# Transposing the normalised activations of the feed-forward part by DMA instead of by TensorE

**Profiler page.** One profiled execution on the slowest core, in us unless ns is written; L12 is line 12 of the kernel. 1 busy time (PEld: TensorE's weight loads), 2 busy tenths in 40 slices (PEclk: granted clock), 3 DMA queues, 4 the chain that ended last, 5 costly groups with the idle time before them and its releaser, 6 DMA issues.

```text
span 2244.8 us, 30635 instructions; the slowest of 8 cores (2229.7 to 2244.8 us)
## 1 busy us (share of the span) xinstructions
PE 2106.5 (94%) x10233; PEld 987.4 (44%) x10392; DVE 1104.4 (49%) x1613; ACT 1326.0 (59%) x1468; POOL 97.4 (4%) x160
## 2 busy tenths in 40 slices
PE   4889989999899888999999999999898899999998
PEld 2444435555444343444444444444343344444443
DVE  4655143455646858444444334432255664763326
ACT  3643664444435577887786666665565586674531
POOL 1000000000000001000000100101001100000000
PEclk9999999999999999999999999999999999999999
DMA  8768699879866179999999999998878788657746
GB/s 281 222 221 270 194 241 255 223 209 212 214 151 203 59 264 326 320 343 333 337 340 339 332 330 326 323 325 293 291 266 278 260 282 293 226 191 258 265 157 225
DMA packets 97590, 588.05 MB, mean 262 GB/s; under 512 B 11229, under 2 KB 11485, under 8 KB 37022
## 3 DMA queue, kind: packets, MB, share of 16 engines
q1 hardware_dynamic: 67182, 474.78, 63.1%
q0 software_dynamic: 18160, 89.27, 15.9%
q10 hardware_dynamic: 12096, 22.03, 3.1%
HBM read 572.53 MB, written 47.19 MB: 276 GB/s over the span
## 4 chain that ended last, share of the span: by engine, by line
PE 65%; DMA 15%; DVE 9%; issue 6%; ACT 5%; DVEq 0%; SPq 0%; ACTq 0%; another core or an unknown queue 0%; POOLq 0%
PE ps L1082 23%; PE ps L1090 17%; DMA wfb<-wut 7%; PE ps L847 4%; PE ps L868 4%; DMA wfb<-wdt 3%; PE ps L952 2%; PE ps L813 2%; PE ps L788 2%; PE ps L825 2%; DMA tern_d<-wfb 1%; PE ps L738 1%; PE ps L1012 1%; DMA tq<-tern_gu 1%; DMA wq_s<-wq 1%
## 5 line engine op out<-in xcount | busy, mean ns | idle before, releaser
L1082 PE MATMUL ps<-xq,tq 128*128 128x512 bf16 x4009 | 907.3, 382 | 16.9 <-DMA tq<-tern_gu 6.2
L1082 PEld LDWEIGHTS ps<-xq,tq 128*128 128x128 fp8e4 x4096 | 401.6, 98 | 505.3 <-issue 34.0
L1892 ACT ACTIVATE wfb<-wfb,small 128x2048 int8<-128x2048 f32 x224 | 445.3, 1998 | 123.8 <-PE ps L1090 63.6
L1090 PE MATMUL ps<-tq,P 128*128 128x512 fp8e4 x2048 | 449.6, 380 | 2.3 <-DVE P L1649 2.3
L1693 ACT ACTIVATE wfb<-wfb 128x2048 f32<-128x2048 f32 x173 | 329.8, 1906 | 121.2 <-DMA wfb<-wut 62.6
L1431 DVE TENSOR_SCALAR tq<-wfb 128x2048 fp8e4<-128x2048 int8 x208 | 254.1, 1223 | 217.8 <-ACT wfb L1892 164.0
L1090 PEld LDWEIGHTS ps<-tq,P 128*128 128x128 bf16 x2048 | 200.4, 98 | 245.3 <-issue 6.2
L1649 DVE SCALAR_TENSOR_TENSOR P<-ps,small,P 128x512 f16<-128x512 f32 x128 | 96.0, 751 | 280.0 <-PE ps L1082 275.7
L1938 ACT ACTIVATE P<-ps 128x512 f16<-128x512 f32 x128 | 71.9, 592 | 144.9 <-PE ps L1021 129.0
L1626 DVE TENSOR_TENSOR P<-P,sig_scr 128x512 f16<-128x512 f16 x128 | 53.5, 418 | 149.2 <-ACT sig_scr L2010 149.2
L868 PE MATMUL ps<-xT,wg_s 128*128 128x512 bf16 x501 | 120.6, 393 | 0.6
(11 more groups left out here) (189 smaller groups left out, 1751.4 us busy)
## 6 DMA issues: line engine op xcount, KB each, us to landing
wfb<-wdt SPq DMA_DIRECT2D x160, 1024.0 KB, 8.1
wfb<-wgt SPq DMA_DIRECT2D x128, 1024.0 KB, 10.2
wfb<-wut SPq DMA_DIRECT2D x128, 1024.0 KB, 12.1
hid<-P POOLq DMA_DIRECT2D x32, 512.0 KB, 11.9
P<-hid POOLq DMA_DIRECT2D x16, 1024.0 KB, 8.8
tern_gu<-tq POOLq DMA_DIRECT2D x52, 256.0 KB, 8.1
tq<-tern_gu ACTq DMA_DIRECT2D x52, 256.0 KB, 7.8
xin<-x_pre SPq DMA_DIRECT2D x8, 1024.0 KB, 8.3
```

What stands on the lines that cost most here:

```text
L1082: mm = t.matmul(out=ps[k % 4][:, 0:512], lhsT=tq[e.slot][:, j, :], rhs=xq[g][:, j, :], start=(j == 0), stop=(j == 15))
L1090: mm = t.matmul(out=ps[bank][:, 0:512], lhsT=XQ_DST[2 + g][k4][:, kk * 512 + tok * 128: kk * 512 + tok * 128 + 128], rhs=w[:, kk * 512:(kk ...
L1892: s.activation(out=w.bitcast(I8T)[:, 0:D], in_=w, func=AF.Copy, scale=is_col[:, m:m + 1]).then_inc(s_wsc, 1)
```

**Old kernel.**

- time, median of 3: 2246.37 us (2239.81 to 2250.93)
- profiled execution, span of the slowest core: 2244.8 us (cores 2229.7 to 2244.8 us)
- TensorE matmul busy: 2106.5 us, 94%
- TensorE weight loads: 987.4 us, 44% (beside the matmuls)
- VectorE busy: 1104.4 us, 49%
- ScalarE busy: 1326.0 us, 59%
- moved by DMA: 588.05 MB, mean 262 GB/s
- chain that ended last: PE 65%, DMA 15%, DVE 9%, issue 6%, ACT 5%

**Task.**

```python
def fwht(x): ...   # Walsh-Hadamard transform along the last axis, times 1/sqrt(n)
def act_quant(x):
    scale = 127.0 / jnp.clip(jnp.max(jnp.abs(x), axis=-1, keepdims=True), EPS)
    return jnp.clip(jnp.round(x * scale), -128.0, 127.0) / scale
def weight_quant(w):
    scale = jnp.clip(jnp.mean(jnp.abs(w)), EPS)
    return jnp.clip(jnp.round(w / scale), -1.0, 1.0) * scale
def h_bitlinear(x, w):
    return jnp.einsum('bsh,oh->bso', act_quant(fwht(x)), weight_quant(w))
def ffn(h, w_gate, w_up, w_down):
    return h_bitlinear(silu(h_bitlinear(h, w_gate)) * h_bitlinear(h, w_up), w_down)

x = x + _layernorm(attention(_layernorm(x)))
x = x + _layernorm(ffn(_layernorm(x), w_gate, w_up, w_down))
```

**Change tried.** The transposes of TensorE and the copies of ScalarE go. In their place ScalarE's queue issues, for each chunk, one DMA that transposes `xh[c]` from SBUF into the same part of `P2[1]`, at the step where the copies stood. The first Hadamard product of a group waits until all four chunks of the group have landed. The PSUM banks that the transposes used in turn with the Hadamard products are counted anew, and two semaphores of the first loads become one.

```diff
--- before.py
+++ after.py
@@ -352,10 +352,10 @@
 
 
 XF = [
-    Transform(0, 4, 4, -13, lambda t: 9.0, lambda t: 9.0, (8, 0, 0, 0, 0, 0),
+    Transform(0, 4, 4, -13, lambda t: 9.0, lambda t: 9.0, (0, 0, 0, 0, 0, 0),
               ([-22 + 2 * c for c in range(4)], [-21 + 2 * c for c in range(4)],
                [-20 + 2 * c for c in range(4)]), 0),
-    Transform(1, 4, 4, 5, lambda t: 2.0, lambda t: 1.7, (32, 4, 4, 3, 2, 4),
+    Transform(1, 4, 4, 5, lambda t: 2.0, lambda t: 1.7, (16, 4, 4, 3, 2, 4),
               ([-12, -8, -4, 0], [-1, -1, 1, 2], [1, 2, 3, 4])),
     Long(2, LAST_1[0], (4, 8)),
     Long(3, LAST_1[1], (5, 24))]
@@ -371,7 +371,7 @@
             done[g, oc // 4] = s + LAG + 1
     for (g, q), s in sorted(done.items(), key=lambda x: (x[1], x[0])):
         saves.setdefault(s, []).append((g, q))
-    u = 48
+    u = 32
     for s in range(NSTEP):
         for g, oc in first.get(s, ()):
             unit["first", g, oc] = u
@@ -560,7 +560,7 @@
     out_t += [[late[4 + 2 * c + h].bitcast(F32) for h in range(2)] for c in range(CPG)]
 
     own_v, own_a = SEM("own_vector"), SEM("own_scalar")
-    s_kf, s_kg, s_kc = SEM("consts_loaded"), SEM("wkg2_loaded"), SEM("consts_cast")
+    s_kf, s_kc = SEM("bf16_consts_loaded"), SEM("consts_cast")
     s_cf, s_hi, s_set = SEM("fp32_consts_loaded"), SEM("hadamard_loaded"), SEM("setup_vector")
     s_xin = [SEM(f"x_loaded{i}") for i in range(2)]
     s_wkf, s_wk = [SEM(f"wk_loaded{i}") for i in range(6)], [SEM(f"wk_cast{i}") for i in range(2)]
@@ -598,6 +598,7 @@
     s_gu, s_gue, s_sig, s_sg = SEM("gu_mm"), SEM("gu_evacuated"), SEM("g_sigmoid"), SEM("g_silu")
     s_dn, s_dnb, s_dev = SEM("dn_tile_used"), SEM("dn_bank_done"), SEM("dn_evacuated")
     s_pv, s_pr, s_xh = SEM("prep_var"), SEM("prep_rstd"), SEM("xhat_ready")
+    s_xdt = SEM("xhat_transposed")
     s_hb, s_hbe = SEM("had_bank_done"), SEM("had_bank_evacuated")
     s_hst = [SEM(f"hidden_stored{g}") for g in range(NG)]
     s_hld = [SEM(f"hidden_loaded{q}") for q in range(8)]
@@ -981,32 +982,20 @@
             t.matmul(out=ps[7][:, 0:1], lhsT=ones_t, rhs=sred[:, 0:1], start=True,
                      stop=True).then_inc(s_sm, 1)
 
-        bank16 = psh[4:7]
         max16, bank7 = psh[7], ps[7]
 
-        def prep_transposes(x, c):
-            t.wait_ge(s_xh, x.n * CPG + c + 1)
-            if x.n == 0 and c == 0:
+        def hadamard_quad(x, q):
+            src = SLOTS[x.n][q]
+            if q == 0:
+                t.wait_ge(s_xdt, 16 * CPG * (x.n + 1))
+            if x.n == 0 and q == 0:
                 t.wait_ge(s_b4e, n_b4)
                 t.wait_ge(s_tu, 7 * H)
                 t.wait_ge(s_oe, 4 * NCH)
-            for half in range(2):
-                u = x.n * 24 + 2 * c + half
+            for jo in range(4):
+                u = x.b_hb + 4 * q + jo
                 if u >= 3:
                     t.wait_ge(s_hbe, u - 2)
-                for i in range(8):
-                    j = half * 8 + i
-                    mm = t.transpose(out=bank16[u % 3][:, i * 128:(i + 1) * 128],
-                                     in_=xh[c][:, j * 128:(j + 1) * 128], identity=idh_t)
-                mm.then_inc(s_hb, 1)
-
-        def hadamard_quad(x, q):
-            src = SLOTS[x.n][q]
-            if q == 0:
-                t.wait_ge(s_hbe, x.b_hb)
-            for jo in range(4):
-                u = x.b_hb + 4 * q + jo
-                t.wait_ge(s_hbe, u - 2)
                 for j in range(4):
                     neg = bin(j & jo).count("1") % 2
                     mm = t.matmul(out=ps[4 + u % 3][:, 0:512],
@@ -1051,9 +1040,6 @@
             for g, oc in FIRST_AT.get(step, ()):
                 first_pass(g, oc, [k for k, gg in UNITS[step - LAG] if gg == g][0])
             for x in XF:
-                for c, at in enumerate(x.t_tr):
-                    if at == step:
-                        prep_transposes(x, c)
                 if step in x.had and x.n < 2:
                     hadamard_quad(x, step - x.had[0])
                 elif step in x.had:
@@ -1918,12 +1902,9 @@
             own(s.activation(out=rstd[:, c:c + 1], in_=rstd[:, c:c + 1], func=AF.Exp, scale=-0.5), s_pr)
 
         def transposed(x, c):
-            for half in range(2):
-                u = x.n * 24 + 2 * c + half
-                s.wait_ge(s_hb, u + 1)
-                s.activation(out=P2[1][:, 48 + half * 8:56 + half * 8, c * 128:(c + 1) * 128],
-                             in_=bank16[u % 3].rearrange("p (j f) -> p j f", j=8),
-                             func=AF.Copy).then_inc(s_hbe, 1)
+            s.wait_ge(s_xh, x.n * CPG + c + 1)
+            s.dma_start_transpose(out=P2[1][:, 48:64, c * 128:(c + 1) * 128], in_=xh[c]
+                                  ).then_inc(s_xdt, 16)
 
         def hadamard_out(x, q):
             for jo in range(4):
@@ -2025,12 +2006,11 @@
                 evacuate(g, tok, 3, 4 * g + tok)
                 final_rstd(g, tok)
     def gpsimd_program(p):
-        p.wait_ge(s_kf, 16)
+        p.wait_ge(s_kf, 32)
         p.tensor_copy(out=im_t[:], in_=k_f[:, 0:256]).then_inc(s_kc, 1)
         p.tensor_copy(out=wkg1_t[:].rearrange("p j c -> p (j c)"), in_=k_f[:, 512:768]
                       ).then_inc(s_kc, 1)
         p.tensor_copy(out=UL[:], in_=k_f[:, 256:512]).then_inc(s_kc, 1)
-        p.wait_ge(s_kg, 16)
         p.tensor_copy(out=wkg2_t[:], in_=wkg2_f[:]).then_inc(s_kc, 1)
         p.wait_ge(s_kc, 4)
         p.tensor_tensor(out=wkg2_t[64:65, :], in0=wkg2_f[64:65, :], in1=wkg2_t[64:65, :],
@@ -2172,7 +2152,7 @@
 
         load_x(0)
         y.dma_start(out=k_f[:], in_=c_k).then_inc(s_kf, 16)
-        y.dma_start(out=wkg2_f[:], in_=wkg2).then_inc(s_kg, 16)
+        y.dma_start(out=wkg2_f[:], in_=wkg2).then_inc(s_kf, 16)
         load_wk(0)
         load_wk(1)
         load_x(1)
```

**Estimate beforehand.** The prediction had each group's first Hadamard product wait for four chunk landings, and weight loads pace about 860 to 1150 us. It summed +7 us, +4 us and +11 us to +22 us, about 2268 us, range 2236 to 2325.

**After the run.** New time over old: 1.029, so slower.

With the change the kernel takes 2304.76 us (median, 2303.23 to 2323.16), against 2248.65 us measured beside it: a ratio of 1.029, 95% interval 1.0261 to 1.0318. Some executions, here and in the experiments, were slow at a lower granted clock on one die, whatever the kernel, and all ratios leave them out; without the one of the kernel before (2518.25 us) its median is 2246.37 us. The change thus costs 58 us by the medians and 57.4 us by the profiled spans (2302.2 - 2244.8); the ratio makes it some 65 us. The prediction was 2268 us, range 2236 to 2325.

What follows compares the result with a forecast made beforehand.

Steps and rivals of the forecast that it cites:

- the transfer priced as a landing only: Both groups' 512 KB chunk transfers: 12 us to land in the first group, 20 us in the second, an estimate.
- 7 us of delay: First group: last chunk lands at 702 + 12 = 714 us instead of 706.7, +7 us.
- forecast 4 us: Second group: last chunk issued near 792 us, landing near 812 instead of 807.6, +4 us.
- some 13 us in group 1: Second group, between 779 and 807 us: TensorE time that goes with the transposes, evacuations and most of their waits.
- its faster rival: Chunks land within 4.6 us, second group gives 13 us back, about 2235 us; faster by over 0.5%: 0.18.
- The term for the load-bound stretch: About 860 to 1150 us: 2 MB more behind weight loads cost 6 to 12 us, taken as 11 us.
- its upper side: Whole kernel, up to 2325 us: long because small pieces may make transposes much slower than copies.
- small pieces among 8 KB ones: Transposes beside weight loads: small pieces may make them much slower than copies; no size given.
- the other side, 2235 us: Whole kernel: first group loses nothing, second regains 13 us against 2 to 3 us of load time; faster: 0.18.

**Why the direction was right and the size too small.**

**The main cause.** The transposes run beside 1 MB weight loads, and there they are slow (20.7 us to land in the median) and hold the queue that issues them (up to 27 us). With the same transposes issued from ScalarE and the same loads, but taking turns, the kernel is 0.5% slower than before, not 2.9%; so about 2.4 points of the 2.9 come from having both in flight at once. Both groups suffer: with group 0 alone by DMA the loss is 1.75%.

**How it reaches TensorE.** By two paths. First, the issue: the transposes of group 0 were issued in 1.5 to 2.1 us each when the loads were small, but beside full loads three of the eight issues took 27, 15.7 and 16.3 us. What stands behind the issue in ScalarE's program does not start meanwhile, so TensorE waits 19.1 us for a projection bank and 10.7 us for a weight tile. Second, the landing: TensorE waits 22.5 us in each group for the last chunk. Small pieces are a part of both. A chunk goes in 2,080 packets of 252 bytes. Plain copies cut into 256-byte pieces cost 1.4% and were held up to 15.9 us at the issue; copies of the same bytes in 4 KB rows cost 0.6% and were never held (0.47 us each).

**What the held issues have in common.** Each of the three began while the chunk before it had not landed: the one of 27 us began at 677.69 and ended at 704.65, when the first chunk, issued at 669.43, had taken 35.4 us to land (704.8). It is not simply a wait for that landing. In group 1 the first chunk, issued at 819.90, landed after 8.1 us, and the second issue was held until 838.17. What holds the issue inside the queue no run shows.

**The step that failed: the transfer priced as a landing only.** The prediction added eight transfers that take 12 and 20 us to land and cost nothing until the barrier. What it left out is the issue, as time of an in-order engine that also evacuates PSUM and scales the weights. It forecast the two first Hadamard products at 714 and 812 us, and they came at 733.8 and 870.4 us. In group 0 it forecast 7 us of delay and 27.1 were measured. The held issue stretched the time from the first chunk's normalised rows to the last chunk's by 21.4 us (47.2 instead of 25.8), and as the core had come to this stage 8.3 us earlier than before the change, the last rows were ready at 715.1 instead of 702.1. The rest is the landing, mis-sized too: 18.6 us from the last issue to the product and not 12. In group 1 it forecast 4 us, and 35.6 were added. There the landing was shorter than forecast, 15.0 us and not 20; the miss is the time of issue. The prediction took it as 792 us. The last chunk's rows were not ready then even in the kernel before, by VectorE's row, which ends at 797.2:

```profile
796.38 0.81 DVE L1453 TENSOR_SCALAR P<-x_res,mv,rstd 128x2048 f16<-128x2048 bf16 x1
```

With copies in 4 KB rows, which never hold ScalarE, the last issue came at 805.6 us; with the transposes it came at 855.3 us, behind three issues of 2.3, 15.7 and 16.3 us and a start that group 0 had put 29 us later.

**The saved transposes gave nothing back.** The prediction credited TensorE with some 13 us in group 1, and its faster rival rested on them. The kernel with copies in 4 KB rows, where nothing is held, tests this: from its first gate product (780.7 us) to group 1's first Hadamard product (818.07) pass 37.4 us, against 32.5 us with the transposes on TensorE (775.1 to 807.63). The work taken away became waiting, 9.58 us for the last landing and 6.8 us for a weight tile clamped by VectorE. The profile before already told it: its transposes stood in stretches where TensorE was waiting for ScalarE (8.03 us) and VectorE (5.2 us over four) anyway. In group 0, with small loads, TensorE waited 8.1 us at the barrier although a chunk landed in under 5.

**The term for the load-bound stretch had the wrong sign.** It put 11 us on 2 MB more behind the loads. Measured, the delay falls from 62.7 us at group 1's Hadamard products to 55.7 us at the last gate and up product; in the kernel with turns taken it falls from 7.8 to 0.9 us. The 2 MB had been counted as if the DMA engines were never idle, but behind group 0's transform they are: between 734 and 745 us the changed kernel has a DMA share of 0.01. That the weight slots filled while TensorE stood, and so shortened the stretch behind, is the likely reason and was not tested.

**The range held, for its upper side.** The prediction named small pieces among 8 KB ones as what could make it worse, and that is a true part of the cause, but no term of its sum rests on it: that the measured time lies inside the range is in part luck, as the held issue, the larger part of the miss in group 0, was not foreseen at all. The kernels with 4 KB copies (0.6% slower) and with turns taken (0.5% slower) show that the other side, 2235 us, was not near: even with most of the contention gone no run gained.

**Transposes against copies.** Beside the weight loads the transposed chunks landed in 20.7 us in the median and the copies in 4 KB rows in 8.2 us. With small loads beside it a transposed chunk of 512 KB landed in 4.5 us at best; the best copy in rows took 4.7 us, beside full loads, and no run has a copy with small loads. The Trainium skill, in "Advanced Engine Details and Errata", X-Bar Transpose (TRN2), says that transpose DMAs on TRN2 are as fast as regular ones. For the landing beside little other traffic nothing here speaks against it; beside the weight loads the measurement decides, and there they are not. Nor are they equal in what they take of the DMA engines. From the shares of ScalarE's queue on the profiles' pages (3.1% of the span before, 5.6% with transposes, 4.3% with transposes and small loads, 3.7% with copies in rows, 4.1% with copies in pieces) a chunk occupies all 16 engines, by estimate, for 7.4 us as a transpose beside the loads, 3.4 us as a transpose beside small loads, 3.0 us as a copy in small pieces and 1.7 us as a copy in rows. The Trainium skill's "DMA: Bandwidth & Descriptors", Queues, rings and completion order, says that a DMA engine takes turns between its queues a packet at a time. That would fit a queue of many small packets losing against one of large ones, as the two copies show, if the packets that the profile counts are the ones meant; packets in turn were not themselves measured.

**What to carry to other kernels.**

Count an issued transfer twice: as a landing that someone waits for, and as an issue that can hold an in-order engine; keep large loads from flying beside one with thousands of small pieces (0.5% lost instead of 2.9%), or put it on a queue whose engine has nothing urgent to do (0.65% lost with SyncE, though fewer loads flew beside it there too). Before crediting an engine with work taken from it, look at what it waits for next in the trace: if the stage is paced by another engine or by a barrier, the saved time turns into waiting. A barrier on the last of several transfers wants other work for the in-order engine between the last issue and the barrier, or it pays the whole landing.

**What was unexpected of the hardware.**

- An issue of a DMA transpose is not free even with little in flight: 1.4 to 2.1 us of ScalarE's time, against 0.47 us for a 512 KB copy in rows. Eight of them at 2 us take as much of ScalarE as the sixteen evacuations of 1.0 us that they replaced.
- Transposes and loads together moved 134 GB/s for 15 us (690 to 705 us), with the engines shown as fully occupied. With copies in 4 KB rows in place of the transposes the same stage (680 to 710 us) moved 356 GB/s, at a share of 0.98. What transposes alone would move no run shows.
- The stalls cost a little more than their length here. In 690 to 705 us, with TensorE idle, its granted clock is 0.50, the 1.2 GHz level, and the 16 products behind the wait take 5.36 to 6.13 us instead of 3.62 us.
